# Row mix of a criss-cross attention kernel: from four 32x128 tiles of the TensorE array to eight 32x64 tiles

## The diff under test

A product of the row mix covered 128 channels of weights (a tile of 32 rows by 128 columns of the array). Now it covers 64 (32 by 64), so that there are twice as many products with the same moving data of 96 columns each. For each part and channel block the four row quarters go through the lower column half first, then through the upper half. Banks, sums, waits and signals are the same; the signal of a bank comes from its last product in the upper half. `MIX_COLS` is 64, `P` 128, `R` 4, `PARTS` 3, `KC` 4, `STRIP` 32.

```diff
-        def mix_part(g, r, i, k, rows, stop):
-
-            return nc.tensor.matmul(bank[C_Z[r]][:, k * W:(k + 1) * W], xr[g % 2][rows, i, k * P:(k + 1) * P],
-                                    pt_rows[g % 2][rows, i, :], start=i == 0 and k == 0, stop=stop,
+        def mix_part(g, r, i, k, at):
+
+            rows = slice(r * STRIP, (r + 1) * STRIP)
+            return nc.tensor.matmul(bank[C_Z[r]][at:at + MIX_COLS, k * W:(k + 1) * W],
+                                    xr[g % 2][rows, i, k * P + at:k * P + at + MIX_COLS],
+                                    pt_rows[g % 2][rows, i, :], start=i == 0 and k == 0, stop=i == PARTS - 1,
                                     skip_group_check=True)
 
         def mix_rows(g):
@@
             for i in range(PARTS):
                 for k in range(KC):
-                    for r in range(R):
-                        last = mix_part(g, r, i, k, slice(r * STRIP, (r + 1) * STRIP), i == PARTS - 1)
-                        if i == PARTS - 1 and k == KC - 1:
-                            last.then_inc(row_mixed[r], 1)
+                    for at in range(0, P, MIX_COLS):
+                        for r in range(R):
+                            last = mix_part(g, r, i, k, at)
+                            if i == PARTS - 1 and k == KC - 1 and at == P - MIX_COLS:
+                                last.then_inc(row_mixed[r], 1)
```

## The program it belongs to

```python
def _cc_attention(q, k, v):
    B, H, W, _ = q.shape
    sv = jnp.einsum('bhwc,bgwc->bhwg', q, k)
    eye = jnp.eye(H, dtype=bool)[:, None, :]
    sv = jnp.where(eye, NEG_INF, sv)
    sh = jnp.einsum('bhwc,bhuc->bhwu', q, k)
    a = jax.nn.softmax(jnp.concatenate([sv, sh], axis=-1), axis=-1)
    av, ah = (a[..., :H], a[..., H:H + W])
    yv = jnp.einsum('bhwg,bgwc->bhwc', av, v)
    yh = jnp.einsum('bhwu,bhuc->bhwc', ah, v)
    return yv + yh
q = jnp.einsum('bhwc,cd->bhwd', x, Wq) + bq
k = jnp.einsum('bhwc,cd->bhwd', x, Wk) + bk
v = jnp.einsum('bhwc,cd->bhwd', x, Wv) + bv
y = _cc_attention(q, k, v) * gamma
return y + x
```

## Where the time went without the edit

| what | value |
|---|---|
| time, median of 3 runs | 485.11 us |
| profiled execution, span of its slowest core | 482.0 us |
| mean granted TensorE clock of that core | 0.993 |
| TensorE busy with matmuls, share of the span | 97% |
| VectorE, ScalarE, GpSimd busy | 67%, 40%, 21% |
| row stage, 300 to 320 us: TensorE, VectorE, ScalarE busy | 20.00, 12.81, 3.36 us |
| row stage, 300 to 320 us: DMA share | 0.75 |
| row stage, 300 to 320 us: granted TensorE clock | 1.00 |

### One profiled run, no edit

How to read it: one execution, slowest core, us unless ns; L and a number is a source line. 1 busy time by engine, 2 the same in 40 slices (tenths; PEclk the granted TensorE clock), 3 DMA queues, 4 the chain that set the end, 5 groups by cost and what they waited for, 6 DMA issues and landing times.

```text
span 482.0 us, 16005 instructions; the slowest of 8 cores (475.4 to 482.0 us)
## 1 busy us (share of the span) xinstructions
PE 466.2 (97%) x5903; PEld 433.2 (90%) x5906; DVE 321.5 (67%) x529; ACT 194.5 (40%) x605; POOL 103.2 (21%) x133
## 2 busy tenths in 40 slices
PE   8999999889999988799999999999999999999997
PEld 4799998578989977699999999999999999999997
DVE  3899998878877763466666666666555666666662
ACT  5599997678878874211111111111111111111110
POOL 6544444845444101000110000100100000000000
PEclk9999999999999999799999999999999999999999
DMA  8989994858887889567787778777687777876433
GB/s 214 338 301 332 293 300 155 209 130 203 216 198 197 212 194 233 162 178 224 215 218 214 210 207 219 221 218 224 201 217 224 220 223 205 227 219 203 176 133 132
DMA packets 39771, 103.81 MB, mean 215 GB/s; under 512 B 5648, under 2 KB 11792, under 8 KB 39696
## 3 DMA queue, kind: packets, MB, share of 16 engines
q1 hardware_dynamic: 39696, 102.78, 75.2%
HBM read 80.35 MB, written 22.41 MB: 213 GB/s over the span
## 4 chain that ended last, share of the span: by engine, by line
PE 89%; DMA 3%; issue 2%; DVE 2%; SPq 2%; POOL 1%; ACT 0%; DVEq 0%; ACTq 0%; POOLq 0%
PE bank L589 14%; PE bank L668 14%; PE bank L669 14%; PE bank L673 14%; PE bank L576 12%; PE bank L468 4%; PE bank L485 3%; PE bank L492 3%; PE bank L488 3%; PE bank L503 3%; PE bank L521 2%; DMA xa<-xt 2%; DMA xc<-x 1%; SPq L321 1%; PE bank L473 1%
## 5 line engine op out<-in xcount | busy, mean ns | idle before, releaser
L668 PE MATMUL bank<-mix_hi,w_v_hi 128*128 128x384 f32 x384 | 131.5, 342 | 0.0
L669 PE MATMUL bank<-mix_hi,w_v_lo 128*128 128x384 f32 x384 | 129.1, 336 | 0.0
L943 DVE TENSOR_TENSOR mix_sum<-bank,mixed 128x384 f32<-128x384 f32 (+2 forms) x100 | 76.0, 821 | 51.4 <-PE bank L589 51.1
L576 PE MATMUL bank<-pt_cols,xc 128*64 128x96 f32 x1536 | 75.4, 252 | 7.6 <-issue 4.3
L673 PE MATMUL bank<-mix_lo,w_v_hi 128*128 128x384 f32 x384 | 82.3, 335 | 0.0
L576 PEld LDWEIGHTS bank<-pt_cols,xc 128*64 128x64 f32 x1536 | 67.6, 139 | 13.8 <-issue 10.1
L458 POOL TENSOR_TENSOR e_in<-e_in,factor_t 96x384 f32<-96x384 f32 x24 | 23.0, 957 | 260.5 <-DMA e_in<-row_exps 235.7
L986 DVE SCALAR_TENSOR_TENSOR xo<-bank,bias_out,xo 128x384 f32<-128x384 f32 x96 | 56.8, 612 | 31.6 <-PE bank L673 31.6
L762 ACT COPY pt_rows<-bank 128x288 f32<-128x288 f32 x24 | 9.6, 400 | 159.0 <-PE bank L468 159.0
L668 PEld LDWEIGHTS bank<-mix_hi,w_v_hi 128*128 128x128 f32 x384 | 72.1, 188 | 0.1
L669 PEld LDWEIGHTS bank<-mix_hi,w_v_lo 128*128 128x128 f32 x384 | 72.2, 188 | 0.0
(11 more groups left out here) (67 smaller groups left out, 524.9 us busy)
## 6 DMA issues: line engine op xcount, KB each, us to landing
xc<-x SPq DMA_DIRECT2D x96, 192.0 KB, 4.2
xr<-x SPq DMA_DIRECT2D x96, 192.0 KB, 5.1
xo<-xt SPq DMA_DIRECT2D x24, 768.0 KB, 6.9
out<-xo SPq DMA_DIRECT2D x23, 768.0 KB, 4.0
xa<-xt SPq DMA_DIRECT2D x22, 768.0 KB, 9.6
row_exps<-e_rows SPq DMA_DIRECT2D x24, 144.0 KB, 4.6
e_in<-row_exps SPq DMA_DIRECT2D x24, 144.0 KB, 4.9
xa<-xt SPq DMA_DIRECT2D x8, 192.0 KB, 5.2
```

The source lines that it names most:

```text
L576: last = nc.tensor.matmul(bank[B_Z[s]][at:at + MIX_COLS, k * H:(k + 1) * H], xc[n % XC][:, k * P + at:k * P + at + MIX_COLS], pt_cols[i % ...
L668: nc.tensor.matmul(y, w_v[0][:, k, cols], mix_hi[g % 2][:, k, :], start=k == 0, stop=False)
L669: nc.tensor.matmul(y, w_v[1][:, k, cols], mix_hi[g % 2][:, k, :], start=False, stop=False)
L943: return nc.vector.tensor_tensor(mix_sum[g % 2][:, :, cols], bank[C_Z[r]][:, 0:KC * W].rearrange("c (k w) -> c k w", k=KC)[:, :, at], mixe ...
```

## On the chip

The kernel now needs 5.1% more time.

The changed kernel took 508.8 us (median of 4 runs, 506.19 to 513.26) against 485.0 us: ratio 1.051, 95% interval 1.0473 to 1.0546. The change made the kernel 24 us slower, where 472 us had been forecast.

A forecast was written before the change was run, and what follows sets the result against it. TensorE was taken to bound the row stage; 24 ns less on each of 24 rounds of 24 groups, about 14 us, less 1 us for DMA, VectorE and the first group, took 485 us to 472 us, range 464 to 492.

The forecast's parts named there:

- TensorE bounds the row stage, and time from the mix comes off the end: Row stage: the chain ending last is 89% TensorE, so time taken from the row mix comes off nearly in full.
- Loads of 128 columns held the round of four tiles, and half as many columns speed it up: Row mix: half as many columns per load bring a round from about 112 ns to about 88 ns, saving about 14 us.
- The rate of issue is not the limit: Row mix on TensorE: records start in bursts at 8 to 10 ns each, so eight starts need only 64 to 80 ns.
- other side: Row mix: TensorE cannot sustain more than one record in 28 ns, giving about 545 us; chance of slower 0.25.

## Review

### Why the prediction was wrong

**TensorE bounds the row stage, and time from the mix comes off the end.** Right, in both directions. In the kernel before, TensorE is busy for 20.0 of 20 us there. What the mix gained and lost is what the kernel gained and lost: the row stage grew by 23.4 us and the kernel by 23.8.

**Loads of 128 columns held the round of four tiles, and half as many columns speed it up.** Right in kind. The load records went from 187 to 132 ns, and a mix that nothing disturbed fell from 2.86 to 2.54 us. The size was off: a round of products over the row quarters was to fall from 112 to 88 ns. Behind a first step of 133 ns three rounds took 82 to 83 ns each, and the later ones 82 to 131 ns, 99.5 ns on the mean (12.4 ns a record). The gain of an undisturbed kernel would have been 7.7 us and not 14.

**The rate of issue is not the limit.** This is the step that failed: the forecast took the rate of issue for no limit and put the cost of supplying twice as many instructions at nothing. It was read from bursts of four starts within some 30 ns. A burst shows how fast instructions that are already there can start, and says nothing of how fast new ones come. The forecast had named this as its other side ("the bursts only spend a backlog"), but looked for it in a steady pace of each record; most of the loss came a level higher, in the delivery of blocks. (By its own terms, 24 groups of 2.6 us more, this other side came to 547 us and not 545.)

**The main cause.** TensorE's instructions come in packets of 256, and the change doubled the instructions of a mix to 384, all run off in 2.5 us. In the kernel before, the shortest block from 210 us on lasted about 7.5 us. With the change a block that lies wholly in a mix is run off in 1.5 to 1.6 us, and the next is mostly not there yet. TensorE then stood still, 28.6 us a core in the row stage instead of 3.1, always at the same place modulo 256 in its stream, and went on 1.2 to 1.7 us after an instruction packet had landed. The clock was also at 1.2 GHz for 12 us more, worth about 5 us. 25.5 us of idle time and 5 of clock less 7.7 of faster mixes are 23 of the 24 us.

Where a block begins decides whether it ends in a stop. For all 8 cores, from 210 us on, worked out from the traces:

```
block of 256 begins ...                     blocks   idle > 0.7 us at its end
changed kernel, at record 16 to 79 of a mix     72   65
changed kernel, at record 0 to 15               40    9
changed kernel, at record 80 to 95              16    2
changed kernel, at record 96 or later          144    0
changed kernel, outside a mix                   72   14
kernel before, anywhere in a mix               142    0
half mix on eight tiles, anywhere in a mix     139    0
```

A block that begins in the last half of a mix goes on through projection products of some 180 ns each, which gives the next one time. One that begins in the very first records was mostly asked for in time: its packet had started about 0.9 us before it, where for blocks that begin at record 16 or later it started 0.8 us after. That TensorE's sequencer runs ahead of the array during the projection, and loses that lead in the mix, is my reading of these two numbers and was not tested.

**The kernel before had such stops too**, around the start of the row stage. Its first row mix lies among the column mixes, and there, on four tiles, a block of 256 instructions ran off in 4.1 us. In all 8 cores TensorE then stopped, for 1.0 to 4.2 us from start to start, at 184 to 188 modulo 256, and went on 1.35 to 1.62 us after an instruction packet had landed. From the timeline of the kernel before, core 0:

```profile
190.02 2.93 PE L589 MATMUL bank<-pt_rows,xr 32*128 32x96 f32 x96
192.88 0.55 PE L576 MATMUL bank<-pt_cols,xc 128*64 128x96 f32 x8
195.97 1.39 PE L576 MATMUL bank<-pt_cols,xc 128*64 128x96 f32 x14 [2.53 <-issue]
```

Column mixes alone did it as well: between 176 and 190 us each core has one stop of 1.0 to 3.0 us on the same grid behind a block without any row mix, which had taken 6.2 to 7.5 us; and one core stopped for 1.1 us inside its second row mix, at 188. So a stop needs neither the eight-tile form nor the change; the trace of the kernel before already held the warning.

**That it is the number of instructions and not the tile form** is shown by these stops on four tiles and by the kernels with half of each row mix left out: 192 instructions a mix on eight 32x64 tiles took 449.7 us, and the same half on four 32x128 tiles 448.9. With a third of the mix on eight tiles, so 256 instructions a mix, the kernel took 1.0094 times the kernel before, with no stop of over 1 us from the second mix on. At 192, 256 and 384 instructions a mix the loss is 0.8, 4.0 and 23.8 us, with 48, 32 and 96 products of 64 channels: it isn't in proportion to them. The order in which quarters and halves were visited did nothing: with each quarter through both halves at once the kernel took 512.8 us in one run, with as many stops.

**How long a delivery takes, and how early it starts,** bound how dense the stream may be. In the stops of the changed kernel the next packet started at the earliest 1.1 to 1.5 us after the restart (5th and 25th percentile of 90), took 1.2 us, and TensorE could go on 1.4 us after it landed: about 4 us for 256 instructions at best, an estimate from these rows. Spreading the mix in three pieces between projection products, with 256 instructions in 3.9 us where it is densest, fell short of that: it took 515.5 us, with 7 stops of over 1 us a core, where the same spreading with four tiles took 500.1 us and had none. It is no fixed threshold. With the mix spread, stops also ended blocks that had lasted up to 8.4 us: where a block of over 5 us ended in a stop, the packet had started only 3.4 to 7.0 us after the block began. With a third of the mix on eight tiles 24 blocks ran off in 2.7 to 3.1 us without a stop, as the packet had started at most 0.7 us after the block's beginning, and mostly before it. What stays open is whether eight tiles would win with a wider spread; a steady supply was not reached in any run with the whole mix on eight tiles. Open too is what makes a packet start early or late: the instruction queue shares the DMA engines with the data, which were busy for 0.6 to 0.9 of the time, and no run took that load away. Nor did a run shift the blocks alone against the mixes.

### What to carry to other kernels

Before a product is cut into more and smaller tiles, count the instructions of the dense stretch, two for each matmul record, and compare the time of 256 of them with a delivery, here about 4 us at best and up to 8 us where the packet started late. A block that is run off faster is at risk of a stop; slower work ahead of it can have its successor fetched in time. Look in the kernel before for such stops, as it may have a few already. "issue" as releaser, with restarts on a grid of 256 instructions and a packet of the instruction queue just before each, is the mark of it in a profile. A burst of close starts proves only that instructions were waiting, so read the pace from the end of a long run of them, and keep small pieces together, as each extra change between tile forms cost about 0.2 us here.

### What the runs showed of the hardware that was not expected

- Eight 32x64 tiles do run side by side. Behind the first round of an undisturbed mix three rounds take 82 to 83 ns each, eight starts 6 to 7 ns apart and a pause of 36 ns; then most starts are 16 to 17 ns apart or nearly together, 12.4 ns on the mean, and a round takes 99.5 ns. That the first records use up what was waiting and the rest run at the pace at which instructions come up is a reading; it fits a mix of core 3 which paused for 77 and 94 ns at 184 to 187 modulo 256 and then had rounds of 82 to 83 ns again. The Trainium skill, "TensorE: Matmul & The Clock Gate", section "Wait — 56ns, not 53.3ns?", has a floor of about 25 ns from start to start of back-to-back products however small they are; products that go to different tiles of the array are well below it in these traces, at 6 to 7 ns in a burst and 12.4 ns sustained.
- A landed block of instructions is not usable at once: in the row stage of the changed kernel the shortest time from the end of its packet to the restart was 1.18 us, the median 1.44.
- Inserting a piece of the row mix between projection products cost 0.38 us each time in the kernel with four tiles (17 us in 22 groups with two more insertions), beyond the work itself.
